# Group 0's two norms moved to ScalarE, its router one step up, and the order of products changed at both ends of an attention loop

**Trace summary.** The page is one execution under the profiler, slowest core; times in us unless marked ns, Lnnn a source line. Parts: engine busy times, 40 slices in busy tenths (PEclk is TensorE's granted clock), DMA queues, the critical chain, the costliest instruction groups (busy, mean ns, idle before and its releaser), DMA issues.

```text
span 333.0 us, 7206 instructions
## 1 busy us (share of the span) xinstructions
PE 284.0 (85%) x2516; PEld 196.3 (59%) x2516; DVE 214.4 (64%) x874; ACT 175.7 (53%) x510; POOL 187.4 (56%) x207
## 2 busy tenths in 40 slices
PE   3985966999998589699999998898579957999997
PEld 1873444754556346467777877786354417964487
DVE  5599999999995753666755779894443650424411
ACT  3287454585553037998888886367412531133310
POOL 3058997979750223697887877884100587008800
PEclk9997899999999899999999999699789995999999
DMA  7820000000001727757476764521006700059001
GB/s 222 263 66 0 1 1 1 3 0 1 0 3 32 189 76 212 224 161 246 143 227 198 217 186 153 145 54 37 0 0 167 181 2 0 1 124 259 1 2 32
DMA packets 28262, 31.88 MB, mean 96 GB/s; under 512 B 5633, under 2 KB 20417, under 8 KB 28225
## 3 DMA queue, kind: packets, MB, share of 16 engines
q1 hardware_dynamic: 27936, 31.34, 32.1%
q10 hardware_dynamic: 288, 0.07, 0.1%
HBM read 20.94 MB, written 10.45 MB: 94 GB/s over the span
## 4 chain that ended last, share of the span: by engine, by line
PE 59%; DVE 26%; ACT 6%; POOL 5%; issue 3%; DMA 1%; POOLq 0%; DVEq 0%; ACTq 0%
PE ps L1560 9%; PE ps L1611 8%; PE ps L1594 6%; PE ps L1596 6%; DVE ps L1059 5%; PE ps L1535 5%; PE ps L1515 5%; PE ps L1380 4%; DVE ps L1062 4%; PE ps L1495 4%; PE ps L1548 4%; DVE ps L1051 4%; DVE region L1068 4%; POOL region L662 3%; ACT region L855 2%
## 5 line engine op out<-in xcount | busy, mean ns | idle before, releaser
L855 ACT ACTIVATE region<-region,nmax 128x120 f32<-128x120 f32 x128 | 49.0, 387 | 14.2 <-DVE nmax L1159 14.2
L627 POOL TENSOR_TENSOR region<-region,maskadd 128x480 f32<-128x480 f32 x32 | 41.8, 1329 | 17.5 <-DMA region<-rel_rows 17.3
L1560 PE MATMUL ps<-hvo,region 120*128 120x128 f32 x256 | 36.7, 294 | 10.5 <-DVE region L1182 10.5
L1560 PEld LDWEIGHTS ps<-hvo,region 120*128 120x128 f32 x256 | 33.3, 203 | 14.0 <-DVE region L1182 11.9
L1283 DVE TENSOR_TENSOR region<-hk,ps 128x512 f32<-128x512 f32 x28 | 19.2, 684 | 31.9 <-ACT hk L867 31.9
L662 POOL TENSOR_TENSOR region<-region,hvo 128x512 f32<-128x512 f32 x22 | 27.2, 1271 | 21.3 <-DMA hvo<-pw_rows 20.4
L867 ACT ACTIVATE hk<-ps 128x512 f32<-128x512 f32 x28 | 16.7, 596 | 38.1 <-PE ps L1596 38.1
L1611 PE MATMUL ps<-hk,region 128*128 128x128 f32 x224 | 27.9, 288 | 6.8 <-POOL region L662 6.5
L1059 DVE TENSOR_REDUCE ps<-ps 128x8 f32<-128x96 f32 x128 | 33.1, 259 | 0.0
L642 POOL TENSOR_TENSOR region<-region,rden 128x480 f32<-128x480 f32 x32 | 31.6, 987 | 2.5
L1611 PEld LDWEIGHTS ps<-hk,region 128*128 128x128 f32 x224 | 27.4, 204 | 8.2 <-POOL region L662 7.4
(11 more groups left out here) (170 smaller groups left out, 558.3 us busy)
## 6 DMA issues: line engine op xcount, KB each, us to landing
rel_rows<-region SPq DMA_DIRECT2D x32, 302.0 KB, 3.1
region<-rel_rows SPq DMA_DIRECT2D x64, 120.0 KB, 2.6
hvo<-pw_rows SPq DMA_DIRECT2D x8, 256.0 KB, 5.0
region<-in_W SPq DMA_DIRECT2D x2, 512.0 KB, 4.4
hvo<-pw_rows SPq DMA_DIRECT2D x4, 224.0 KB, 4.5
hvo<-pw_rows SPq DMA_DIRECT2D x4, 192.0 KB, 4.2
hvo<-pw_rows SPq DMA_DIRECT2D x4, 160.0 KB, 4.2
xs<-in_x SPq DMA_DIRECT2D x2, 256.0 KB, 3.6
```

The source lines that it names most:

```text
L627: nc.gpsimd.tensor_tensor(rel[:, m % 3, half, :, :].rearrange("p k (j b) -> p k j b", b=2), rel[:, m % 3, half, :, :].rearrange("p k (j b) ...
L855: ins = nc.scalar.activation(pbuf[:, k % 4, b, :], pbuf[:, k % 4, b, :], ACT.Exp, bias=nmax[:, c:c + 1], accum_out=rsum[:, c:c + 1])
L1560: ins = nc.tensor.matmul(ps[:, Y_BANK, bl * C:(bl + 1) * C], pT[:, k % 4, bl, :], hvo[:, g * GB + bl, q, place * C:(place + 1) * C], start ...
```

**Timings so far.**

- time, median of 3 runs: 336.94 us (336.0 to 337.01)
- profiled execution: time, span: 334.78 us, 333.0 us
- mean granted TensorE clock: 0.954 of full speed
- busy: PE, DVE, ACT, POOL: 85%, 64%, 53%, 56%
- PE's waits for others, 110 to 300 us: about 26 us
- PE busy in 200 to 214, 214 to 226, 226 to 238, 238 to 250 us: 11.70, 11.24, 6.85, 9.65 us
- granted clock in those stretches: 0.87, 0.87, 0.99, 0.78

**Computes.**

```python
x = x + _L0_attn_ref(_layernorm(x), ...)
# cross attention: q = _layernorm(x), k = v = ctx
hq = (q @ Wq).reshape(Bq, Lq, D_K, N_HEADS)
attn = jnp.einsum('bidn,bjdn->bijn', hq, hk)
b_full = jnp.einsum('bidn,jdn->bijn', hq, head_r)
attn = attn + jnp.take_along_axis(b_full, idx[None, :, :, None], axis=2)
attn = attn + (hk . ub_w) + (head_r . vb_w)[idx]
attn = softmax(where(mask, -INF, attn / sqrt(D_MODEL)), axis=2)
out = jnp.einsum('bijn,bjdn->bidn', attn, hv) * sigmoid(q @ head_w)[:, :, None, :]
out = out.reshape(...) @ Wo + q
x = x + layernorm(out) * ln_g + ln_b
# experts, xf = _layernorm(x)
top_logits, idx = jax.lax.top_k(xf @ Wg, 2)
w = scatter(idx, softmax(top_logits))
h = silu(xf @ W1[e]) * (xf @ W2[e])
y = sum_e w[e] * (h @ W3[e]) + (silu(xf @ Ws1) * (xf @ Ws2)) @ Ws3
x = x + y
```

**Modification.**

- The position products of a unit's first half come ahead of the next query projection in the first four steps, and VectorE copies out the queries of six units instead of four (EARLY_QUERIES).
- The products, the tanh and the scaling of the head gates move from step 3 to step 4.
- Both normalisations of group 0 move from VectorE to ScalarE (norm_out(0, ...) at steps 15 and 17, with a small shift on VectorE); the transpose and the router move a step up, and the router's stages are spread over three steps.
- Three hidden units instead of five start inside the loop, and their products on VectorE come a step later. The transpose of group 0's shares moves from before the last value products to behind them.
- Group 1's norms start two units earlier; its transpose is put beside unit 12 and its router ahead of down(0), where both stood inside down(0).

```diff
--- before.py
+++ after.py
@@ -342,14 +342,17 @@
         STEPS = NP + VALUES
         HALF = PAIRS - 1 + VALUES
 
-        POST_AT = {HALF + 1: (0, 1, 2), HALF + 2: (3, 4, 6), HALF + 3: (7, 8, 9), HALF + 4: (10,)}
-        Z3_AT = HALF + 5
-        ROUTE_STAGES_AT = {Z3_AT + 1: (0, 1, 2, 3, 4, 5, 6), Z3_AT + 2: (7, 8, 9, 10, 11, 12)}
-        GATES_AT = 3
-        EARLY_UPS = {STEPS - 3: (0,), STEPS - 2: (1, 2), STEPS - 1: (3, 4)}
-        UP_EARLY = 5
-        POST_BESIDE = {5: (0, 1), 6: (2,), 7: (3,), 10: (7, 8), 11: (9,), 12: (10,)}
-        NORM_BESIDE = (8, 13)
+        POST_AT = {HALF + 1: (0, 1, 2), HALF + 2: (4, 6), HALF + 3: (7, 8, 9)}
+        NORM_AT_STEP = {HALF + 2: 0, HALF + 4: 1}
+        Z3_AT = HALF + 4
+        ROUTE_STAGES_AT = {Z3_AT + 1: (0, 1), Z3_AT + 2: (2, 3, 4, 5, 6), Z3_AT + 3: (7, 8, 9, 10, 11, 12)}
+        GATES_AT = SCORES
+        EARLY_QUERIES = SCORES + 2
+        EARLY_UPS = {STEPS - 3: (0,), STEPS - 2: (1,), STEPS - 1: (2,)}
+        UP_EARLY = 3
+        POST_BESIDE = {3: (0, 1), 4: (2,), 5: (3,), 8: (7, 8), 9: (9,), 10: (10,)}
+        NORM_BESIDE = (6, 11)
+        Z3_BESIDE = 12
         DOWN_AT = ((4, 0), (5, 0), (6, 0), (7, 0))
         DOWN_FIRST = 8
 
@@ -663,7 +666,7 @@
 
             inverse_roots(4, 1)
             scale_hidden(0, 0)
-            pool.wait_ge(y_normed, GB)
+            pool.wait_ge(y_normed, B)
             nc.gpsimd.tensor_tensor(qn[:, GB:B, :], qn[:, GB:B, :],
                                     rows_s[:, 1:2, :].to_broadcast([128, GB, C]), ALU.mult).then_inc(pool_own, 1)
             pool.wait_ge(bias_added, 1)
@@ -866,13 +869,13 @@
                     act.wait_ge(hid_ready, u - 2)
                 nc.scalar.activation(gact[:, u % 3, :], ps[:, up_bank(u), :], ACT.Silu).then_inc(act_ready, 1)
 
-            def norm_out(stage, ready):
+            def norm_out(g, stage, ready):
 
                 src = xs if stage else qn
-                act.wait_ge(shift_ready, stage + 1)
-                for b in range(GB, B):
+                act.wait_ge(shift_ready, 2 * g + stage + 1)
+                for b in range(g * GB, (g + 1) * GB):
                     nc.scalar.activation(qn[:, b, :], src[:, b, :], ACT.Identity, scale=rs[:, b:b + 1],
-                                         bias=nmr[:, stage, b - GB:b - GB + 1]).then_inc(ready, 1)
+                                         bias=nmr[:, stage, b % GB:b % GB + 1]).then_inc(ready, 1)
 
             def shares_out(g):
                 act.wait_ge(pwT_ps, g + 1)
@@ -888,32 +891,34 @@
             for s in range(STEPS):
                 if 1 <= s <= NP:
                     full_out(HALVES * (s - 1) + 1)
-                if SCORES <= s + 1 < NP:
+                if EARLY_QUERIES <= s + 1 < NP:
                     hq_out(s + 1)
+                if s in NORM_AT_STEP:
+                    norm_out(0, NORM_AT_STEP[s], z3_ready if NORM_AT_STEP[s] else y_normed)
                 if s < NP:
                     full_out(HALVES * s)
+                if s == GATES_AT:
+                    gates_out()
                 if SCORES <= s < NP + SCORES:
                     exponentials(2 * (s - SCORES))
-                if s == Z3_AT:
+                if s == Z3_AT + 1:
                     z3_out(0)
                 if SCORES <= s < NP + SCORES:
                     exponentials(2 * (s - SCORES) + 1)
-                if s == GATES_AT:
-                    gates_out()
-                if s == STEPS - 1:
-                    shares_out(0)
+                if s == Z3_AT + 2:
+                    route_exponentials(0)
                 for i in EARLY_UPS.get(s, ()):
                     gate_act(0, i)
-                if s == Z3_AT + 1:
-                    route_exponentials(0)
-
+
+            shares_out(0)
             for i in range(UP_EARLY, UNITS):
                 gate_act(0, i)
                 if i == NORM_BESIDE[0]:
-                    norm_out(0, y_normed)
+                    norm_out(1, 0, y_normed)
                 if i == NORM_BESIDE[1]:
-                    norm_out(1, z3_ready)
-            z3_out(1)
+                    norm_out(1, 1, z3_ready)
+                if i == Z3_BESIDE:
+                    z3_out(1)
             route_exponentials(1)
             shares_out(1)
             for i in range(UNITS):
@@ -1182,10 +1187,11 @@
                 nc.vector.tensor_copy(pT[:, k % 4, :, :], ps[0:J, PT_BANKS[k % 2], :].rearrange("p (b i) -> p b i", b=GB)
                                       ).then_inc(pT_ready, 1)
 
-            def shift(stage):
-
-                dve.wait_ge(rs_ready, 5 + stage)
-                nc.vector.scalar_tensor_tensor(nmr[:, stage, :], mv[:, GB:B, 0], -1.0, rs[:, GB:B],
+            def shift(g, stage):
+
+                bs = slice(g * GB, (g + 1) * GB)
+                dve.wait_ge(rs_ready, 3 + 2 * g + stage)
+                nc.vector.scalar_tensor_tensor(nmr[:, stage, :], mv[:, bs, 0], -1.0, rs[:, bs],
                                                ALU.mult, ALU.mult).then_inc(shift_ready, 1)
 
             def post(g, stage):
@@ -1198,12 +1204,10 @@
                     aggregate(b0, b1)
                 elif stage == 2:
                     variance(b0, b1)
-                elif stage == 3 and g:
-                    shift(0)
                 elif stage == 3:
-                    normalise(qn, qn, b0, b1, 3)
+                    shift(g, 0)
                 elif stage == 4:
-                    settle()
+                    dve.wait_ge(y_normed, GB)
                     own(nc.vector.tensor_tensor(qn[:, b0:b1, :], qn[:, b0:b1, :],
                                                 rows_s[:, 1:2, :].to_broadcast([128, GB, C]), ALU.mult))
                 elif stage == 6:
@@ -1219,10 +1223,8 @@
                     aggregate(b0, b1)
                 elif stage == 9:
                     variance(b0, b1)
-                elif stage == 10 and g:
-                    shift(1)
                 elif stage == 10:
-                    normalise(qn, xs, b0, b1, 4, z3_ready)
+                    shift(g, 1)
 
             def logits(g):
                 dve.wait_ge(route_ps, g + 1)
@@ -1299,35 +1301,37 @@
 
             queries_early(0)
             for s in range(STEPS):
-                if s + 1 < SCORES:
+                if s + 1 < EARLY_QUERIES:
                     queries_early(s + 1)
-                if s == GATES_AT:
-                    dve.wait_ge(gate_t, 1)
-                    nc.vector.tensor_scalar(gate[:, :, :], gate[:, :, :], 0.5, 0.5, ALU.mult,
-                                            ALU.add).then_inc(gate_ready, 1)
                 for i in range(2):
                     k, turned = 2 * (s - SCORES) + i, 2 * (s - VALUES) + i
                     if s >= VALUES:
                         turned_out(turned)
                     if i == 0 and SCORES < s <= NP + SCORES:
                         denominators(k - 1)
-                    if i and s == Z3_AT + 1:
-                        logits(0)
+                    if i == 0 and s in NORM_AT_STEP:
+                        shift(0, NORM_AT_STEP[s])
                     if SCORES <= s < NP + SCORES:
                         with_positions(k)
                         maximum(k)
                 if SCORES <= s < NP + SCORES:
                     denominators(2 * (s - SCORES))
+                if s == GATES_AT:
+                    dve.wait_ge(gate_t, 1)
+                    nc.vector.tensor_scalar(gate[:, :, :], gate[:, :, :], 0.5, 0.5, ALU.mult,
+                                            ALU.add).then_inc(gate_ready, 1)
                 if s == HALF:
                     attended(0)
                 for stage in POST_AT.get(s, ()):
                     post(0, stage)
-                if s == STEPS - 1:
-                    attended(1)
-                for i in EARLY_UPS.get(s, ()):
+                if s == Z3_AT + 1:
+                    logits(0)
+                for i in EARLY_UPS.get(s - 1, ()):
                     hidden(0, i)
                 for stage in ROUTE_STAGES_AT.get(s, ()):
                     route(0, stage)
+            attended(1)
+            hidden(0, UP_EARLY - 1)
 
 
             for i in range(UP_EARLY, UNITS):
@@ -1488,10 +1492,10 @@
 
             def hq_project(pair):
                 g, p = pair // PAIRS, pair % PAIRS
-                if 0 < pair <= SCORES:
+                if 0 < pair <= EARLY_QUERIES:
                     pe.wait_ge(hq_early, pair)
                 elif pair:
-                    pe.wait_ge(hq_ev, pair - SCORES)
+                    pe.wait_ge(hq_ev, pair - EARLY_QUERIES)
                 nc.tensor.matmul(ps[:, HQ_BANK, :], Wq_s[:, p * 128:(p + 1) * 128],
                                  qT[:, g * GT:(g + 1) * GT], start=True, stop=True).then_inc(hq_ps, 1)
 
@@ -1499,13 +1503,14 @@
 
                 m, half = u // HALVES, u % HALVES
                 p = m % PAIRS
-                if m < SCORES:
+                if m < EARLY_QUERIES:
                     pe.wait_ge(hqv_early, m + 1)
```

(59 more changed lines are left out.)

**Predicted.** Waits were taken to end with ScalarE at the front, VectorE's late copies at 200 to 250 us, then the shares and GpSimd's scaling. With the front's 0.7 inside the 7, 4 + 2 is 6: 336.9 - 6 = 331.0 us, range 326.5 to 335.5.

**Effect.** Faster: a run takes 4.7% less time than it did.

| | before | after |
|---|---|---|
| time, median | 336.98 us (336.0 to 337.73, 4 runs) | 320.11 us (319.38 to 322.05, 4 runs) |
| ratio | | 0.9527, 95% interval 0.9484 to 0.9570 |
| profiled execution: time, span | 334.78, 333.0 us | 322.05, 320.3 us |
| mean granted TensorE clock | 0.954 | 0.963 |

The quotient of the two medians is 0.950; it is not the ratio of the table, but lies inside its interval. The profiled execution of after is the slowest of its four; the other three had spans of 317.6 to 318.7 us at a clock of 0.968 to 0.979. So the traces explain 12.7 us of spans directly, and the other 4.2 us of the medians' difference stand in no trace.

A forecast was written before the change was run, and what follows sets the result against it.

The forecast's parts named there:

- Both normalisations leave VectorE, counted at 3 us: Attention loop: group 0's two normalisations leave VectorE, 4.3 us fewer less two small shifts; with little ScalarE slack, 3 us counted.
- The router and the first hidden unit no longer stand before the copy at 236.42 us, another 3 to 4 us: VectorE's queue late in the loop: router and first hidden unit no longer precede that copy, giving another 3 to 4 us.
- The last value products at about 246 us, 7 us earlier: End of the loop: the last value products, ending at 253.1 us before, would end some 7 us sooner, at about 246.
- Not all of it arrives, and down starts only some 4 us earlier: Loop to down: shares' transpose gains only 3 us, group 1's norms wait for shares; down starts only some 4 us earlier.
- Down no longer has the turn and router among its products, about 2 us: Down stage: group 1's turn and router no longer stand among its products, saving about 2 us.
- The front, 0.7 us: Front: gate products (1.89 us) leave the chain, but ScalarE takes the gates before the first exponentials; 0.7 us gain.
- strongest way to the other side: ScalarE's norms delay exponentials as much as VectorE gains; values only 2 us sooner, whole about 339 us; slower given 0.09.

**Why the prediction was wrong.**

The prediction was 331.0 us, with 326.5 to 335.5 as its range. Measured were 320.11 us against 336.98, a ratio of 0.9527 (0.9484 to 0.9570). The direction was right; the size missed by 10.9 us, and the range with it. By the traces 4.6 us of this are the start of the products of down for group 0 (down(0)), and 2.1 us their length. The other 4.2 us stand in no trace: the medians differ by 16.9 us and the two profiled executions by 12.7.

The main cause of the outcome is the order of VectorE's queue in the last steps of the attention loop: the product of a hidden unit, which has to wait for ScalarE's Silu, no longer stands ahead of the copies that TensorE's value products need. With VectorE's products of the first hidden units put back in the step of their up products, and all else as changed, the kernel took 330.56 us (0.9796 of before). TensorE then waited 3.78 us for the copy, and the products behind the wait ran at about half rate. Next to it stands the place of group 1's transpose and router. With their products put back inside down(0), the kernel took 325.64 us (0.9661). Built up from before, moving group 0's norms alone gave 334.38 us against 335.91, adding the new order of the last steps gave 326.82, and adding group 1's earlier norms, transpose and router 320.73 us. The share of the new front on top isn't settled. One run sets the limit of this account: with only the head gates put back the kernel took 323.96 us, and its trace has a lower clock in stretches whose program is the same. So a difference of some 3 us between two kernels can come from there.

- **Both normalisations leave VectorE, counted at 3 us.** Too high, and not by the mechanism that was meant. With that part alone the time fell by 1.5 us, and the stretch of the trace in which they stand by 2.2 us. VectorE's busy time fell there (26.6 to 23.3 us), but TensorE's idle time didn't (3.6 and 4.0 us): the other waits for copies grew. The 2.2 us are the granted clock of that stretch, 0.89 before and 1.00 with the norms moved. ScalarE had room: TensorE's waits for its copies of the position products were 3.1 us and then 3.2.
- **The router and the first hidden unit no longer stand before the copy at 236.42 us, another 3 to 4 us.** Right for the hidden unit and sized too low; wrong for the router, of which nine short operations still stand right ahead of that copy in the changed kernel (233.4 to 235.5 us), where TensorE's wait is 0.35 us. From the first up products to the last value products the trace went from 23.3 to 11.3 us. TensorE's idle time in it fell from 6.95 to 0.35 us, and its busy time from 16.35 to 10.95 us. A hidden unit takes about 1.7 us of up products, and one of them left the stretch; the remainder is mostly the clock. The prediction had no term for the clock. But behind the wait of 4.6 us in the kernel before, it was at the lower of its two levels: products that take 1.02 us took 1.91 and 1.43. TensorE: Matmul & The Clock Gate in the Trainium skill says in "Part 1: The HAM clock gate" that the array's clock is gated by how busy TensorE has been recently and has two levels, 1.2 and 2.4 GHz. The trace agrees: 0.85 granted over the stretch before, 1.00 after.
- **What the same step left out.** The router's step up wasn't free. Its products now wait 3.0 us for ScalarE's copy of the transposed rows, queued behind exponentials, and the sixteen value products behind that wait took 2.83 us instead of 2.05. From step 15 to the first up products, norms alone took 27.8 us and the changed kernel 31.8. So the new order gave 11.9 us and took 4.0 us.
- **The last value products at about 246 us, 7 us earlier.** They ended at 244.5, 8.6 us earlier. That this came out near is partly luck: 2.2 us with the norms, 12.0 - 4.0 us in the last steps, and 1.6 us lost ahead of step 15, where executions of the same program differ by as much.
- **Not all of it arrives, and down starts only some 4 us earlier.** This is the step that failed. Down started 8.6 us earlier (268.52 against 277.16 us): everything arrived. The prediction took the 11.5 us from the transpose of the shares to GpSimd's first scaling as the way of the shares through DRAM. In the trace of before that scaling did not wait for the shares. GpSimd had started an inverse root at 259.82 us, for which it had waited on VectorE's variance, and scaled right behind it. In the changed kernel the wait for the shares is visible, 3.46 us (both rows stand behind this list). There the way takes 9.6 us (244.47 to 254.06 us). An estimate from it puts the shares of the kernel before at 258.9 us, so 9.6 of the 11.5 us were their way and 1.9 were GpSimd's other work. The first scaling came 6.7 us earlier (260.81 to 254.06), not 3: the 3.3 us foreseen, 1.5 because the value products ended sooner, and these 1.9. From that scaling to down it then took 14.46 us instead of 16.35, since GpSimd no longer waits 1.87 us for ScalarE's norm: group 1's norms start two units earlier. With them two units later, the way from the last values to down was 25.9 us, against 24.0 in the changed kernel and 24.1 before. The scaling did hold a hidden unit behind it, as foreseen (1.4 us of TensorE's wait), but down's own wait fell from 6.5 to 1.5 us.
- **Down no longer has the turn and router among its products, about 2 us.** This term was mis-sized: down(0) went from 16.8 to 12.7 us. The moved products are 0.85 + 0.81 us on the chain and a wait of 0.3 us, as foreseen. The other 2.1 us are the clock again, 0.85 before and 1.00 after, and the prediction had nothing for it. With the products put back, they no longer fill the wait ahead of down. It was 3.1 us instead of 1.5, and the first sixteen records of products ran in 3.32 us, where at the full clock the 88 of the changed kernel took 10.09 us, or 1.83 us for sixteen.
- **The front, 0.7 us.** Not confirmed and not refuted. With the front of before the changed kernel took 320.73 us, and the two intervals overlap. The executions differ more at the start than the front is worth: the same program text up to step 15 took 86.4 us in one trace and 88.9 us in another. The prediction did miss ScalarE's table load of 1.28 us, which now stands between scores and first exponentials on the chain. ScalarE: Activation LUTs in the Trainium skill gives about 1,283 ns for such a load under "What ACT_TABLE_LOAD costs", and the trace agrees, at 1.28 us.

GpSimd's inverse root in the kernel before, and its first scaling in the changed kernel (start us, us, line, instruction, idle before in brackets):

```profile
259.82 1.02 POOL L512 TENSOR_TENSOR rs<-var,neg_half 128x4 f32<-128x4 f32 x1 [21.29 <-DVE var L946]
```

```profile
254.06 1.27 POOL L665 TENSOR_TENSOR region<-region,hvo 128x512 f32<-128x512 f32 x1 [3.46 <-DMA hvo<-pw_rows]
```

The strongest way to the other side, that ScalarE's norms would delay the exponentials by as much as VectorE gains, did not come true: with the norms alone the kernel was 0.9943 of before (0.9918 to 0.9968).

**What to carry to other kernels.**

Where TensorE is the engine that ends last, look at the granted clock behind each of its waits of some microseconds, and price the wait with what the clock takes: here up to nearly twice its length (3.78 us of wait and 2.88 us of slower products). Work moved from behind a wait into it then gains twice, as itself and as clock: 2.0 and 2.1 us in down(0). In an in-order queue, put an operation whose input comes from the far end of the step (here the product behind a Silu behind the exponentials) behind the copies that the next step needs, even if it then runs a step late. Before the distance between two events is taken for a latency, look at what the second event's engine was doing just before it: of an 11.5 us distance here 1.9 us were another wait of GpSimd, and the term built on it was short. And look at TensorE's idle and busy time apart: a stretch that became 2.2 us shorter had no less waiting in it.

**What the hardware showed that was not expected.**

- How much a wait cost in clock. After waits of 3.12, 3.78 and 6.53 us the next products ran at about half rate (3.32, 3.78 and 3.78 us for sixteen records). After the same wait of 2.98 us for the router's rows, sixteen value products took 2.83 us in the changed kernel and 3.76 us in the one with only the gates put back. After a wait of 1.5 us, down(0) took 12.7 us at a granted clock of 1.00 in two executions, and 14.3 us at 0.88 in two others. So the length of the wait didn't decide it by itself.
- The profiled executions of kernels with the same program up to step 15 differ there by 2.5 us (86.4 and 88.9). A difference of 1 or 2 us in that stretch of one trace tells nothing of the change.
- ScalarE's table load took 1.28 us in both places, and the tanh behind it started at once (133.98 + 1.28, tanh at 135.27).
